# Mixture-of-experts pages: token activations as TensorE weights on two column tiles, h turned back, down product on four 64x64 tiles

## What was changed

The gate and up products exchange weights and moving data: 64 turned token rows are the weights, and the expert's 128 gate and up columns move past them. The two halves of a page write to output partitions 0 to 63 and 64 to 127 (two column tiles). So tokens lie on partitions and gate and up side by side in the free dimension: the Silu becomes one instruction over 128x256 instead of 64x512, and the product with up one over 128x256 instead of two over 64x256. h then has the tokens on partitions, and two new transposes per quad (`turn_h`) turn it back, with a new copy by VectorE (`turned_h`). Down becomes eight products per quad on 64x64 tiles instead of four on the whole array, and each half quad's results alternate between two PSUM banks that one ScalarE copy reads, so that `down` of a quad waits for the copy of the quad just before it. TensorE turns h of a quad ahead of the next quad's `gate_up`. The zeroing of `h_t` goes, and the last two sums of the shared expert move.

```diff
 
 
         bank_s = ps("bank_s", RG * CHUNK)
-        bank_q = ps("bank_q", 512)
-        bank_o = ps("bank_o", 512)
+        bank_y = ps("bank_y", 1024)
+        bank_q, bank_o = bank_y[:, 0:512], bank_y[:, 512:1024]
         bank_r = ps("bank_r", 512)
         bank_w = ps("bank_w", 512)
         chunk = [bank_s[:, c * CHUNK:(c + 1) * CHUNK] for c in range(RG)]
...
         y_s = [y_all[:, j * QUAD:(j + 1) * QUAD, :] for j in range(SLOTS)]
         ctx_t = y_all[0:DC, :, :]
         pxt = [sb(f"pxt{j}", [P, QUAD * P]) for j in range(2)]
-        s_act = sb("s_act", [INTER, QUAD, HALVES, U])
-        h_t = [sb(f"h_t{j}", [HALVES * INTER, QUAD, HALVES, U]) for j in range(2)]
+        s_act = sb("s_act", [P, QUAD, INTER])
+        h_s = [sb(f"h_s{j}", [P, QUAD, INTER]) for j in range(2)]
+        h_t = [sb(f"h_t{j}", [ROWS * INTER, QUAD // ROWS, P]) for j in range(2)]
         gu_now = [sb(f"gu_now{i}", [P, QUAD, HALVES, 2 * INTER]) for i in range(2)]
-        d_now = [sb(f"d_now{i}", [HALVES * INTER, QUAD, D]) for i in range(3)]
-        y_ps = (bank_o, bank_q)
+        d_now = [sb(f"d_now{i}", [ROWS * INTER, QUAD // ROWS, HALVES, D]) for i in range(3)]
+        ht_ps = bank_r[:, 0:QUAD // ROWS * P]
+        y_ps = [bank[:, 0:QUAD // ROWS * D] for bank in (bank_q, bank_o)]
+        y_both = bank_y[:, :].rearrange("p (b k m h) -> p b k m h", b=ROWS, k=2, h=D)[:, :, 0, :, :]
         sh_act = [sb(f"sh_act{i}", [P, TOK]) for i in range(2)]
         sh_h = [sb(f"sh_h{i}", [P, TOK]) for i in range(2)]
         ys = [flat[:, i * TOPK * D:(i + 1) * TOPK * D].rearrange("p (k h) -> p k h", k=TOPK)
...
 
             def page_result(q):
                 j = q % SLOTS
-                act.wait_ge(y_done, q + 1)
+                act.wait_ge(y_done, HALVES * ROWS * (q + 1))
                 if q >= SLOTS:
                     act.wait_ge(y_out[j], 16 * (q // SLOTS))
-                copy(y_s[j][:, :, :], y_ps[q % 2][:, :].rearrange("p (g h) -> p g h", g=QUAD)).then_inc(y_ready, 1)
+                copy(y_s[j][:, :, :].rearrange("p (m b) h -> p b m h", b=ROWS), y_both).then_inc(y_ready, 1)
 
             upper_experts = {}
 
...
                                    skip_runtime_bounds_check_because="it packs four results of max_index over E experts")
                 lower_experts[q] = [(v // E ** g) % E for g in range(QUAD)]
                 if q >= 2:
-                    dve.wait_ge(gu_done, q - 1)
+                    dve.wait_ge(gu_done, HALVES * (q - 1))
                 for g, e in enumerate(lower_experts[q]):
                     copied = dve.tensor_copy(gu_now[q % 2][:, g, 0, :], w_gu[:, bass.ds(e, 1), :].rearrange("p e i -> p (e i)"))
                 copied.then_inc(gu_lower, 1)
 
             def fetch_d_lower(q):
                 if q >= 3:
-                    dve.wait_ge(y_done, q - 2)
+                    dve.wait_ge(y_done, HALVES * ROWS * (q - 2))
                 for g, e in enumerate(lower_experts.pop(q)):
-                    copied = dve.tensor_copy(d_now[q % 3][0:INTER, g, :],
-                                             w_d[0:INTER, bass.ds(e, 1), :].rearrange("p e h -> p (e h)"))
+                    m, rows = rows_of(g)
+                    copied = dve.tensor_copy(d_now[q % 3][rows, m, 0, :], w_d[rows, bass.ds(e, 1), :].rearrange("p e h -> p (e h)"))
                 copied.then_inc(d_lower, 1)
+
+            def turned_h(q):
+                dve.wait_ge(ht_done, q + 1)
+                if q >= 2:
+                    dve.wait_ge(y_done, HALVES * ROWS * (q - 1))
+                dve.tensor_copy(h_t[q % 2][:, :, :].rearrange("p m t -> p (m t)"), ht_ps).then_inc(ht_ready, 1)
 
             def combine(n):
 
...
                     pack_experts(q + 2)
                 dve.wait_ge(act_ready, q + 1)
                 if q >= 2:
-                    dve.wait_ge(y_done, q - 1)
-                for h in range(HALVES):
-                    dve.tensor_tensor(h_t[q % 2][h * INTER:(h + 1) * INTER, :, h, :],
-                                      gu_ps[q % 2][INTER:2 * INTER, :].rearrange("p (g h t) -> p g h t", g=QUAD, h=HALVES)[:, :, h, :],
-                                      s_act[:, :, h, :], ALU.mult).then_inc(h_ready, 1)
+                    dve.wait_ge(ht_done, q - 1)
+                dve.tensor_tensor(h_s[q % 2][:, :, :], gate_and_up(q)[:, :, 1, :], s_act[:, :, :], ALU.mult).then_inc(h_ready, 1)
                 if q == 0:
+                    turned_h(0)
                     fetch_d_lower(0)
+                    for b in range(SHARED_LATE, B):
+                        shared_sum(b)
                     pack_experts(2)
                     fetch_gu_lower(2)
                     fetch_d_lower(1)
-                    for b in range(SHARED_LATE, B):
-                        shared_sum(b)
-                elif q + 2 < NQ:
+                else:
                     if q == 1:
                         fetch_d_lower(2)
-                    fetch_gu_lower(q + 2)
-                    fetch_d_lower(q + 2)
+                    if q + 2 < NQ:
+                        fetch_gu_lower(q + 2)
+                    turned_h(q)
+                    if q + 2 < NQ:
+                        fetch_d_lower(q + 2)
                 combine_next(q)
 
             def shared_product(b):
...
                 pe.wait_ge(gu_upper, q + 1)
                 for u in range(HALVES * QUAD):
                     g, h = divmod(u, HALVES)
-                    last = mm(gu_ps[q % 2][:, u * U:(u + 1) * U], gu_now[q % 2][:, g, h, :], pxt[q % 2][:, u * U:(u + 1) * U])
-                last.then_inc(gu_done, 1)
+                    last = mm(gu_ps[q % 2][h * U:(h + 1) * U, g * 2 * INTER:(g + 1) * 2 * INTER], pxt[q % 2][:, u * U:(u + 1) * U],
+                              gu_now[q % 2][:, g, h, :])
+                    if g == QUAD - 1:
+                        last.then_inc(gu_done, 1)
+
+            def turn_h(q):
+                pe.wait_ge(h_ready, q + 1)
+                if q > 0:
+                    pe.wait_ge(ht_ready, q)
+                transposes([ht_ps[:, m * P:(m + 1) * P] for m in range(QUAD // ROWS)],
+                           [h_s[q % 2][:, m * ROWS:(m + 1) * ROWS, :].rearrange("p g i -> p (g i)") for m in range(QUAD // ROWS)], ht_done)
 
             def down(q):
-                pe.wait_ge(h_ready, HALVES * (q + 1))
+                pe.wait_ge(ht_ready, q + 1)
                 pe.wait_ge(d_lower, q + 1)
                 pe.wait_ge(d_upper, q + 1)
-                if q >= 2:
-                    pe.wait_ge(y_ready, q - 1)
+                if q >= 1:
+                    pe.wait_ge(y_ready, q)
                 for g in range(QUAD):
-                    last = mm(y_ps[q % 2][:, g * D:(g + 1) * D], h_t[q % 2][:, g, :, :].rearrange("p h t -> p (h t)"), d_now[q % 3][:, g, :])
-                last.then_inc(y_done, 1)
+                    m, rows = rows_of(g)
+                    for h in range(HALVES):
+                        last = mm(y_ps[g % ROWS][h * U:(h + 1) * U, m * D:(m + 1) * D], h_t[q % 2][rows, m, h * U:(h + 1) * U],
+                                  d_now[q % 3][rows, m, h, :])
+                        if m == QUAD // ROWS - 1:
+                            last.then_inc(y_done, 1)
 
             def shared_gate_up(b):
                 cols = slice(b * TOK, (b + 1) * TOK)
...
             for b in range(SHARED_LATE, B):
                 shared_gate_up(b)
             pe.wait_ge(sh_added, SHARED_LATE)
-            pe.wait_ge(h_zeroed, 2)
             for q in range(NQ):
                 gate_up(q)
                 if q + 1 < NQ:
                     page_x(q + 1)
+                if q == 1:
+                    pe.wait_ge(sh_added, B)
                 if q > 0:
                     down(q - 1)
                 if q == 0:
                     for b in range(SHARED_LATE, B):
                         shared_down(b)
+                turn_h(q)
             down(NQ - 1)
 
 
```

More of the change, by code:

```diff
@@ L47 @@
 QUAD = 4
+ROWS = 2
 SLOTS = 4
@@ L241, in build @@
         pxt_done, pxt_ready, gu_done, act_ready, h_ready = sem("pxt_done"), sem("pxt_ready"), sem("gu_done"), sem("act_ready"), sem("h_ready")
-        y_done, y_ready, h_zeroed = sem("y_done"), sem("y_ready"), sem("h_zeroed")
+        y_done, y_ready, ht_done, ht_ready = sem("y_done"), sem("y_ready"), sem("ht_done"), sem("ht_ready")
         gu_lower, gu_upper, d_lower, d_upper = sem("gu_lower"), sem("gu_upper"), sem("d_lower"), sem("d_upper")
@@ L263, in quads_before, with rows_of, gate_and_up @@
             return min((E // HALVES + FILL * (b + 1)) // QUAD, NQ)
+        def rows_of(g):
+            m, r = divmod(g, ROWS)
+            return m, slice(r * INTER, (r + 1) * INTER)
+        def gate_and_up(q):
+            return gu_ps[q % 2].rearrange("p (g c i) -> p g c i", g=QUAD, c=2)
         def on(n):
@@ L603, in fetch_gu_upper @@
                 if q >= 2:
-                    act.wait_ge(gu_done, q - 1)
+                    act.wait_ge(gu_done, HALVES * (q - 1))
```

(22 more changed lines are left out.)

## What the kernel has to compute

```python
x = x + xattn(layernorm(x), ctx_768)
# in the mixture of experts, with xn = layernorm(x), T = 4096 tokens of H = 128:
h = silu(einsum('th,eih->eti', xn, eg_w)) * einsum('th,eih->eti', xn, eu_w)   # 64 inner columns
routed = einsum('eti,ehi,te->th', h, ed_w, comb)                             # comb: 6 weights per token
x = x + shared + routed
```

## Where the time went without the edit

| | |
|---|---|
| median of 3 runs | 629.47 us (628.02 to 631.07) |
| the profiled execution: time, span | 627.72 us, 625.8 us |
| busy in the span: PE, PEld | 424.6 us (68%), 340.8 us (54%) |
| busy in the span: DVE, ACT, POOL | 450.8 us (72%), 349.2 us (56%), 391.0 us (62%) |
| granted TensorE clock, mean | 0.75 of full speed |
| quads run from, to | about 325 us to 535 us of the span |

### Its profile

One profiled execution on the slowest core, in us unless ns is written; L12 is line 12 of the kernel. 1 busy time (PEld: TensorE's weight loads), 2 busy tenths in 40 slices (PEclk: granted clock), 3 DMA queues, 4 the chain that ended last, 5 costly groups with the idle time before them and its releaser, 6 DMA issues.

```text
span 625.8 us, 11824 instructions
## 1 busy us (share of the span) xinstructions
PE 424.6 (68%) x2980; PEld 340.8 (54%) x2980; DVE 450.8 (72%) x2325; ACT 349.2 (56%) x1002; POOL 391.0 (62%) x425
## 2 busy tenths in 40 slices
PE   2887878887887887623778999888888888400000
PEld 1555555565555554312668998888888888400000
DVE  7358898889889889768546667888888888522222
ACT  3455555555555554423128999998889988300000
POOL 3000677777777777777730007777777777777773
PEclk9978575557557555655798999999999999855555
DMA  7803243334344344222133557777777775522221
GB/s 223 271 22 133 87 143 130 114 133 136 131 136 137 135 133 135 85 85 83 54 114 88 155 150 198 189 201 199 207 199 201 199 197 154 139 67 63 59 63 38
DMA packets 89747, 84.25 MB, mean 135 GB/s; under 512 B 10256, under 2 KB 76816, under 8 KB 89680
## 3 DMA queue, kind: packets, MB, share of 16 engines
q1 hardware_dynamic: 76272, 57.93, 31.6%
q0 software_dynamic: 12288, 25.29, 14.7%
q10 hardware_dynamic: 1120, 0.28, 0.2%
HBM read 39.21 MB, written 44.25 MB: 133 GB/s over the span
## 4 chain that ended last, share of the span: by engine, by line
POOL 40%; issue 21%; DVE 13%; ACT 13%; PE 6%; ACTq 3%; DMA 1%; DVEq 1%; POOLq 0%; SPq 0%
POOL pages L408 28%; DVE xb L1046 6%; POOL empty L441 5%; POOL p_t L441 5%; ACT d_now L460 4%; ACT gu_now L460 3%; ACT s_act L621 3%; PE bank_s L1119 2%; POOL rstd L398 2%; DVE d_now L1034 2%; DVE h_t L1062 2%; ACTq L460 2%; PE bank_q L1119 1%; DVE gu_now L1027 1%; ACT pxt L460 1%
## 5 line engine op out<-in xcount | busy, mean ns | idle before, releaser
L441 POOL DMA_INDIRECT p_t<-results,place_i x96 | 92.0, 958 | 84.3 <-DMA results<-y_s 55.6
L1119 PE MATMUL bank_s<-pxt,gu_now 128*128 128x64 f32 x896 | 112.5, 279 | 22.8 <-ACT pxt L460 20.0
L1119 PEld LDWEIGHTS bank_s<-pxt,gu_now 128*128 128x128 f32 x896 | 104.9, 192 | 33.3 <-ACT pxt L460 32.8
L408 POOL DMA_INDIRECT pages<-payload,place_i x96 | 93.4, 972 | 36.8 <-issue 27.9
L408 POOL DMA_INDIRECT pages<-pg,place_i x96 | 92.9, 967 | 28.5 <-issue 28.2
L441 POOL DMA_INDIRECT empty<-results,place_i x96 | 91.5, 953 | 29.3 <-issue 27.1
L1062 DVE TENSOR_TENSOR h_t<-bank_s,s_act 64x256 f32<-64x256 f32 x112 | 47.8, 427 | 31.4 <-ACT s_act L621 29.6
L460 ACT ACTIVATE gu_now<-w_gu 128x128 f32 x224 | 51.3, 298 | 15.3 <-DVE expert_i L1013 14.3
L1046 DVE SCALAR_TENSOR_TENSOR xb<-empty,weight,xb 128x128 f32<-128x128 f32 x96 | 33.7, 351 | 33.5 <-DMA empty<-results,place_i 30.7
L482 ACT ACTIVATE p_t<-bank_s 128x512 f32<-128x512 f32 x64 | 33.0, 603 | 38.2 <-PE bank_s L1119 38.2
L1046 DVE SCALAR_TENSOR_TENSOR xb<-p_t,weight,xb 128x128 f32<-128x128 f32 x96 | 33.8, 352 | 27.6 <-DMA p_t<-results,place_i 24.7
(11 more groups left out here) (166 smaller groups left out, 962.8 us busy)
## 6 DMA issues: line engine op xcount, KB each, us to landing
pg<-pages SPq DMA_DIRECT2D x56, 258.0 KB
results<-y_s SPq DMA_DIRECT2D x56, 256.0 KB, 2.6
pages<-empty SPq DMA_DIRECT2D x18, 774.0 KB, 5.1
w_gu<-in_expert_gu SPq DMA_DIRECT2D x16, 256.0 KB
w_d<-in_expert_d SPq DMA_DIRECT2D x32, 128.0 KB
out_x<-xb SPq DMA_DIRECT2D x16, 128.0 KB, 3.2
xb<-in_x SPq DMA_DIRECT2D x3, 512.0 KB, 7.6
pages<-payload,place_i POOLq DMA_INDIRECT x96
```

Of the source, the lines that this page charges most:

```text
L408: pool.indirect_dma_start(out=pages[:, :], out_offset=bass.IndirectOffsetOnAxis(ap=place_i[:, TPB * n + t, k:k + 1], axis=0), in_=payload[ ...
L441: pool.indirect_dma_start(out=ys[n % YS_SLOTS][:, k, :], out_offset=None, in_=results[0:landed * QUAD * P, :], in_offset=bass.IndirectOffs ...
L1119: return pe.matmul(dst, w, v, start=True, stop=True)
```

## A guess before measuring

ScalarE was taken to pace the quads until about 375 us, then GpSimd's gathers to set the end; 629.5 - 3.2 (earlier first gather) - 1.3 (shorter combined quads) = 625.0 us, range 620.5 to 631.5 us.

## Measured

The edit cost 1.3% of the run time.

The changed kernel took 638.42 us (median of 8 runs, 632.86 to 640.31), the kernel before 629.61 us (10 runs, 626.57 to 634.70). The ratio is 1.013 with a 95% interval of 1.0092 to 1.0169: slower by about 8 us (the medians differ by 8.8 us). The profiled execution took 635.88 us, with a span of 633.9 us.

The account below looks back on a forecast made before the run.

Parts of the forecast that it names:

- The terms for the new instructions: Per quad: Silu 0.40 us, 0.19 less; one 427 ns product traded for a VectorE copy; gate and up 1.0 to 1.4 us.
- 17 quads, each 0.19 us shorter: Before the gathers: the first gather waits for 17 quads, each 0.19 us shorter, so it starts 3.2 us earlier.
- The second term: During 21 combines inside the quads: excess over the gathers at most 21 x 0.12 = 2.5 us, half counted, 1.3 us.
- Anything faster per quad is lost behind GpSimd: From about 375 us GpSimd's gathers set the end, 240 us for all 192, so further gains per quad don't count.
- The slower rival: TensorE chain without column-tile overlap: two quads and a combine about 8.0 us, costing 8 us, about 634 us; slower had chance 0.14.

## Afterwards

### Why the prediction was wrong

It forecast 625.0 us (620.5 to 631.5) and a faster kernel; measured were 638.42 us, 1.3% slower (1.0092 to 1.0169). The main cause is a cost that had no term in the sum. In each quad ScalarE and VectorE fill `d_now` with four down copies each, and the new layout sends them to partitions 0 to 63 and 64 to 127 in turn. A copy whose rows start elsewhere than those of the one before begins only when that one is done, on ScalarE 0.31 us behind its start instead of 0.20. The four took 1.25 us instead of 0.90 on ScalarE, and on VectorE mostly 0.92 to 1.18 us instead of 0.62 to 0.81 in the combined quads. With the copies of the changed kernel merely reordered, so that rows change once among four, it took 625.49 us; in the kernel before, alternating rows alone raised the time from 628.89 to 636.70 us.

Below, a pair means two quads and the combine behind them, from quad 15 on, while GpSimd gathers; a combine is VectorE's sum of one token tile, and it frees the buffer for a later gather.

- **The terms for the new instructions were right.** The Silu was forecast at 0.40 us and took 0.384. The gate and up products on two column tiles were to take 1.0 to 1.4 us a quad and took 1.10 at the full clock. One product less against one copy more cancelled: 0.42 and 0.42 us for two products of 0.43. The Trainium skill (TensorEngine Tiling, Key Properties) says that tiles can load and multiply in parallel and that a change of tiling mode drains TensorE. The trace agrees with both: 1.10 us instead of 2.00 for the gate and up products of a quad, and 0.17 us of idle time at each change between tiled and whole-array work.
- **The first gather was to come 3.2 us earlier; it came 0.5 us earlier.** The step "17 quads, each 0.19 us shorter" failed in both its factors. ScalarE did set the pace, and gained 0.21 us by the Silu, but had two changes of rows a quad before and four after, at 0.11 us each: 0.21 - 0.22, and a quad without combine took 3.475 us instead of 3.50. The gain per quad was real without that cost: with the copies in row order, two changes, a quad took 3.236 us. But 17 quads were too many. In every trace the first gather starts between the Silu of quad 12 and that of quad 13 (in the changed kernel at 375.4 us, between 374.3 and 377.8), as the stores are issued among page loads that run four quads ahead. So in row order the time from the first Silu to the first gather fell only from 46.3 to 45.2 us; with the change as it was it rose to 47.6. The first gather was 0.5 us earlier all the same because the first Silu was 1.9 us earlier; over seven traces, one of each kernel, that start lies anywhere from 327.8 to 332.3 us. The first five quads took 22.2 us instead of 20.5.
- **The second term, 1.3 us from shorter pairs, was mis-sized.** It came from a pair of 7.62 us against six gathers in 7.5 us. The mean pair took 7.58 us, and a gather 1.26 us (191 steps from the first to the last in 240.7 us; the profile's row counts 25 gathers in 30 us, not the 24 that were read), so six took 7.56 us. Over 21 pairs the excess is then 0.4 us, not 2.5. With the copies in row order the gathers took 240.4 us from first to last.
- **"Anything faster per quad is lost behind GpSimd" was right, but it was used in one direction only.** A pair stood at 7.58 us, just above six gathers, with VectorE and ScalarE both nearly full (26 of 30 us). The pair went to 8.77 us, and a pair slower than the gathers comes through, though not from the first moment: four gather buffers hide some of it. From the first to the last gather, pairs of 7.87, 8.24 and 8.35 us took no longer than those of 7.58 us (240.1, 239.3 and 240.4 us); pairs of 8.44 us took 244.4, of 8.77 us 249.5 and of 9.52 us 264.4 us. So the quads of the changed kernel ended 23 us later and the kernel 8 us later. It is also why separate cures, each only a part of the pair's loss, bring nearly the same time: copies in fixed partitions 625.75 us (7.87 us a pair), in row order 625.49 us (8.35), no work on expert numbers on VectorE 627.87 us (8.24).
- **The slower rival had the place right, and the cause and the price wrong.** It was a pair of about 8.0 us and a time of 634 us by a chain over TensorE, if its column tiles did not overlap. They do, and the loss appears in the kernel before too, which has no such chain. A pair of 8.0 us would have cost nothing, as those of up to 8.35 us show. Turning h a quad later took 651.50 us, but that version let the copy of turned h wait behind a combine, so how much the chain by itself costs stays open.
- **A second missing term is on VectorE.** Between the product and the gate-up copies its sequencer works out four expert numbers, about 0.12 to 0.19 us each. Two products (0.89 us) covered that; one (0.42 us) doesn't: the unchanged gate-up copies began 0.65 us behind the start of the product and took 0.9 to 1.3 us in most quads. With fixed experts, so without this work, they began 0.34 us behind it and took 0.62 to 0.79 us, and the pair fell from 8.77 to 8.24 us. Shortening an instruction ahead of register work paid only in part.

The pair grew by 1.19 us, from 7.58 to 8.77, and the runs say how the two costs share it: alternating rows alone added 0.86 us to the kernel before, and fixed partitions took 0.90 us from the changed one; the work on expert numbers took 0.53 us. They overlap, since either sum exceeds the loss.

The kernel with reordered copies ended near the 625.0 us that were forecast, but not by the forecast's sum. Its median is 3.4 us below that of the kernel before, and its trace shows 1.1 us of that between the first Silu and the first gather and 0.4 us from the first to the last gather; the rest is open.

### What to carry to other kernels

When a layout is changed, look at what it does to the instructions that only fill it: a sequence of short copies on one engine is cheaper when consecutive ones start at the same partition, so group them by rows. Read a row's busy time over its count beside its mean duration: where the first comes up to the second, an overlap has gone. And before counting a gain that lands behind a limit, ask what the same limit does with a loss, and how much of one its buffers hide: here nothing was lost up to 8.35 us a pair, and 8 us at 8.77.

### What the runs showed of the hardware

- On ScalarE a 64x128 copy takes about 0.29 us, and the next one starts 0.20 us behind it on the same rows and 0.31 us on others. On VectorE it is 0.135 and 0.23 us for a copy of 0.21 us. The Trainium skill (VectorE: DVE Perf Modes, Two Vector instructions with no wait between them) states it for VectorE, as a model: an instruction whose input or output starts in another quadrant of partitions than the last one's in the same memory is held until all earlier ones have finished. The trace agrees: 0.72 us for four copies with one change, 0.92 us with three. For ScalarE the Trainium skill (ScalarE: Activation LUTs, What ACT_TABLE_LOAD costs) says that back-to-back activations overlap by about 93 ns; these runs show 0.09 us on the same rows, and none across a change of rows: 1.01 us for four copies with one change, 1.25 us with three.
- In the combined quads before, TensorE's granted clock was 1.00, the level of 2.4 GHz, in every stretch from 420 to 510 us. In the changed kernel, with 2 to 3 us of idle time in each combine, it fell to 1.2 GHz in short stretches: the granted mean was 0.84, 0.89 and 0.89 in the three stretches of 30 us, and 0.55 from 453.3 to 455.3 us, where the gate and up products of a quad took 1.86 us instead of 1.10:

```profile
452.99 0.44 PE L1131 MATMUL bank_r<-ident,h_s 128*128 128x128 f32 x2 [2.94 <-DVE h_s L1077]
453.36 1.86 PE L1135 MATMUL bank_s<-gu_now,pxt 128*64 128x128 f32 x16
```

The kernel before with alternating rows, whose TensorE work is unchanged, shows 0.89, 0.89 and 0.92 too, so it takes no shortened TensorE work to bring the clock down. With copies in fixed partitions the clock is as low (0.88, 0.86, 0.91) and the kernel takes 625.75 us, so it is no main cause.
